# Attention score tiles in rounds of four over four row groups

## What was changed

`m` and `s` tiles are issued in rounds: one `scores` step on PE takes two `s` tiles and two `m` tiles, waits for the four banks of all of them, and then issues their matmuls part by part in turn. The distance between the `m` and the `s` tiles (`LEAD`, in rounds) is such that the four tiles of a round have four different heads, thus row groups. In attention 4 the `m` tiles are reordered for that, and its rounds have one or two `s` tiles. Banks: groups 20 to 23 (the last four of attention 3) get banks 1 to 6, and the rest of attention 3 goes from five banks to four; token work in those groups keeps bank 0. In attention 2 the two tiles of a step (`hf` 0 and 1) are issued as a pair with their matmuls in turn. The plan's widths and places of token work are changed with it. The arithmetic of each tile is the same.

```diff
+ROUNDS = {1: 4, 3: 32, 4: 6}
+LEAD = {1: 2, 3: 4, 4: 2}
+M_HEADS_4 = ((0, 2), (0, 3), (0, 0), (0, 1), (1, 2), (1, 3), (2, 2), (2, 3), (1, 0), (1, 1), (2, 0), (2, 1))
+def s_tiles(a, x):
+    if a != 4:
+        return [2 * x, 2 * x + 1]
+    return [x // 3 * 5 + i for i in ((0,), (1, 2), (3, 4))[x % 3]]
+def m_head(a, i):
+    return M_HEADS_4[i][1] if a == 4 else (i + 2) % 4
...
     if kind in ("m", "m_turn", "s"):
-        return (2, 3, 4, 5, 6) if attention(step[1]) == 3 else (3, 4, 5, 6)
+        return (1, 2, 3, 4, 5, 6) if 20 <= step[1] < 24 else (3, 4, 5, 6)
...
-    if kind in ("o_turn",):
-        return (0, 1) if attention(step[1]) in (2, 3) else (0, 1, 2)
+    if kind == "o_turn":
+        return (0, 1) if attention(step[1]) == 2 else (0,) if 19 <= step[1] < 24 else (0, 1, 2)
...
-    return (0, 1) if (s, b) in ((2, 1), (3, 0), (3, 1), (4, 0), (4, 1), (5, 0)) else (0, 1, 2)
+    return (0, 1) if (s, b) in ((2, 1), (3, 0), (4, 0)) else (0,) if (s, b) == (5, 0) else (0, 1, 2)
...
+def group_run(plan, a, start, first, then):
+    rounds, lead = ROUNDS[a], LEAD[a]
...
+    for c in range(-lead, 9 * rounds):
+        t, width = time(c), time(c + 1) - time(c)
+        gs, xs = c // rounds - 1, c % rounds
+        gm, xm = (c + lead) // rounds, (c + lead) % rounds
+        gi_s, gi_m = (a - 1) * 8 + gs, (a - 1) * 8 + gm
+        weighed = [("s", gi_s, i) for i in s_tiles(a, xs)] if gs >= 0 else []
+        maxima = [("m", gi_m, i) for i in (2 * xm, 2 * xm + 1)] if gm < 8 else []
+        tiles = [x for both in zip(weighed, maxima) for x in both] if len(weighed) == len(maxima) else maxima + weighed
+        plan.at(t, *tiles, ("scores", *tiles))
+        plan.at(t + 0.3 * width, *[("m_red",) + x[1:] for x in maxima], *[("exp",) + x[1:] for x in weighed])
...
@@ def topk_run
+                    plan.at(start + (v - 1.15) * step, ("c_score", gi, t, 0), ("c_score", gi, t, 1), ("c_scores", gi, t))
-                        plan.at(t0 - 1.6 * step, ("c_score", gi, t, hf))
...
@@ def make_plan
-    W = 56.0
+    R0, R1 = 2.6, 1.75
+    W0, W1 = ROUNDS[3] * R0, ROUNDS[3] * R1
     A3 = T + 0.1
-    end = group_run(plan, 3, A3, W, 0.1, 2.6)
-    plan.spread(token_slots(3, 1), A3 + 2, A3 + 2.6 * W)
+    end = group_run(plan, 3, A3, R0, R1)
+    plan.spread(token_slots(3, 1), A3 + 2, A3 + 2.6 * W0)
...
@@ def tensor_program
+        elif kind == "scores":
+            tiles = step[1:]
+            for tile in tiles:
+                for signal in g.emptied(*tile):
+                    since(pe, signal)
...
+            for j in range(4):
+                for tile in tiles:
+                    if j < parts_of(tile):
+                        into, left, right = operands(m, tile, j)
+                        last = nc.tensor.matmul(g.bank(*tile)[:, into], left, right, start=True, stop=True)
+                        if j == parts_of(tile) - 1:
+                            last.then_inc(m.m_mm if tile[0] == "m" else m.s_mm, 1)
...
+        elif kind == "c_scores":
...
+            for hh in range(2):
+                for hf in range(2):
+                    r = 2 * (gi % 2) + hf
+                    rows = slice(HW * r, HW * r + HW)
+                    last = nc.tensor.matmul(g.bank("c_score", gi, t, hf)[:, hh * C:hh * C + S2], m.q2[b][rows, u, t * P:(t + 1) * P],
+                                            m.kc[rows, u, hh, b, :], start=True, stop=True)
```

More of the change, by code:

```diff
@@ L232, in token_slots, with time @@
     return out
[L235 to L258, removed]
+def group_run(plan, a, start, first, then):
+    rounds, lead = ROUNDS[a], LEAD[a]
+    per = rounds // PV_STEPS[a]
+    turn = 5 * rounds
+    def time(c):
+        return start + first * (min(c, turn) + lead) + then * max(c - turn, 0)
+    for c in range(-lead, 9 * rounds):
[8 more added lines that the diff above has]
+        plan.at(t + 0.3 * width, *[("m_red",) + x[1:] for x in maxima], *[("exp",) + x[1:] for x in weighed])
+        if gm < 8 and xm == rounds - 1:
+            plan.at(t + 0.9 * width, *([("m_neg", gi_m)] if a == 3 else []), ("m_turn", gi_m), ("m_copy", gi_m), ("max_rows", gi_m))
+        if gs >= 0 and xs % per == per - 1:
+            d = xs // per
+            t1, width = time(c + 1), time(c + 2) - time(c + 1)
+            plan.at(t1 + 0.4 * width, ("pv", gi_s, d))
+            if (d + 1) % (PV_STEPS[a] // 2) == 0:
+                half = (d + 1) // (PV_STEPS[a] // 2) - 1
+                plan.at(t1 + 0.9 * width, ("o_copy", gi_s, half))
+                plan.at(t1 + 1.5 * width, ("o_turn", gi_s, half))
+                plan.at(t1 + 1.9 * width, ("o_norm", gi_s, half))
+    return time(9 * rounds)
@@ L298, in make_plan @@
                 ("load_gate", 1), ("load_out", 1), ("gate_out", 0), ("gate_out", 1)])
-    W = 13.0
+    R = 3.2
+    W = ROUNDS[1] * R
     plan.spread(mod, T + 0.4 * W, T + 2 * W)
-    plan.spread(token_slots(1, 1), T + 0.1, T + 3.2 * W)
+    plan.spread(token_slots(1, 1), T + 0.1, T + 3.0 * W)
     plan.at(T + 3.3 * W, ("load_w", "wa1"))
-    end = group_run(plan, 1, T, W, 0.4, 1.6)
+    end = group_run(plan, 1, T, R, R)
     ctx = [[("ctx_turn", 0), ("ctx_turn", 1)], [("ctx_copy", 0), ("ctx_copy", 1)]]
@@ L310, in make_plan @@
     plan.spread(ctx, T + 3.3 * W, T + 5.2 * W)
-    plan.spread(token_slots(2, 0), T + 5.4 * W, T + 8.6 * W)
+    plan.spread(token_slots(2, 0), T + 6.0 * W, T + 9.4 * W)
     step = 2.6
-    A2 = end + 2
+    A2 = end + 3
     half = 32 * step
@@ L328, in make_plan @@
     plan.at(T + 20, ("tails_set",))
-    W = 56.0
+    R0, R1 = 2.6, 1.75
+    W0, W1 = ROUNDS[3] * R0, ROUNDS[3] * R1
     A3 = T + 0.1
-    end = group_run(plan, 3, A3, W, 0.1, 2.6)
-    plan.spread(token_slots(3, 1), A3 + 2, A3 + 2.6 * W)
[L333 to L337, removed]
+    end = group_run(plan, 3, A3, R0, R1)
+    plan.spread(token_slots(3, 1), A3 + 2, A3 + 2.6 * W0)
+    plan.at(A3 + 2.65 * W0, ("load_w", "w1"), ("load_row", 6), ("load_row", 7), ("load_out", 5))
+    plan.spread(token_slots(4, 1), A3 + 3.2 * W0, A3 + 3.9 * W0)
+    plan.spread(token_slots(5, 0), A3 + 5.25 * W0, A3 + 5.25 * W0 + 2 * W1)
+    plan.at(A3 + 5.3 * W0 + 2.2 * W1, ("load_row", 8), ("load_out", 6))
+    R = 2.6
+    W = ROUNDS[4] * R
     A4 = end + 2 - W
-    end = group_run(plan, 4, A4, W, 0.4, 1.6)
-    plan.spread(token_slots(5, 1), A4 + W + 5, A4 + 4 * W)
-    plan.at(A4 + 4 * W, ("load_row", 9), ("load_out", 7))
+    end = group_run(plan, 4, A4, R, R)
+    plan.spread(token_slots(5, 1), A4 + W + 8, A4 + 4.2 * W)
+    plan.at(A4 + 4.3 * W, ("load_row", 9), ("load_out", 7))
     six = [[block_slots(6, b, n) for n in range(2)] for b in range(2)]
-    plan.spread(six[0][0][0], A4 + 5.6 * W, A4 + 7 * W)
-    plan.spread(six[0][0][1] + six[0][1][0][:0], end + 3, end + 38)
+    plan.spread(six[0][0][0], A4 + 6.2 * W, A4 + 7.4 * W)
+    plan.spread(six[0][0][1], end + 3, end + 38)
     plan.spread(six[0][1][0], end + 24, end + 37)
@@ L607, in place_of, with parts_of, operands @@
     return tiles[ATT_OF_STAGE[s], b, 2 * (u % 2) + odd][:, n * 512:(n + 1) * 512]
+def parts_of(tile):
+    kind, gi, i = tile
+    at = attention(gi)
+    if at == 1:
+        return 4
+    return min(3, TB - M_HEADS_4[i][0] * 3) if at == 4 and kind == "m" else 1
+def operands(m, tile, j):
+    kind, gi, i = tile
+    at, b = attention(gi), batch_of(gi)
+    u, odd = half_heads(gi)
+    q = m.q_of[at, b, gi % GB]
+    if kind == "m":
+        h = m_head(at, i)
+        rows = slice(HW * h, HW * h + HW)
+        if at == 1:
+            here = slice((i // 4 * 4 + j) * P, (i // 4 * 4 + j + 1) * P)
+            return slice(j * P, (j + 1) * P), q[rows, here], m.k_of[at, b, gi % GB][rows, here]
+        if at == 3:
+            t, kc = i // 8, i // 4 % 2
+            return slice(0, 512), q[rows, t * P:(t + 1) * P], m.k_of[at, b, gi % GB][rows, kc * 512:(kc + 1) * 512]
+        t = M_HEADS_4[i][0] * 3 + j
+        return slice(j * S2, (j + 1) * S2), q[rows, t * P:(t + 1) * P], m.kc[rows, u, odd, b, :]
+    if at == 1:
+        h, here = i % 4, slice((i // 4 * 4 + j) * P, (i // 4 * 4 + j + 1) * P)
+        rows = slice(HW * h, HW * h + HW)
+        return slice(j * P, (j + 1) * P), m.k_of[at, b, gi % GB][rows, here], q[rows, here]
+    if at == 3:
+        qc, kt, h = i // 32, i // 4 % 8, i % 4
+        rows = slice(HW * h, HW * h + HW)
+        return slice(0, 512), m.k_of[at, b, gi % GB][rows, kt * P:(kt + 1) * P], q[rows, qc * 512:(qc + 1) * 512]
+    qc, h = i // 5, i % 5 - 1
+    if h < 0:
+        return slice(0, 512), m.kt[:, u, odd, b, :], q[:, qc * 512:(qc + 1) * 512]
+    rows = slice(HW * h, HW * h + HW)
+    return slice(0, 512), m.kc[rows, u, odd, b, 0:P], q[rows, qc * 512:(qc + 1) * 512]
 def tensor_program(nc, pe, m, plan, g, a):
@@ L612, in tensor_program @@
         kind = step[0]
-        if step in plan.bank:
+        if step in plan.bank and kind not in ("m", "s", "c_score"):
             bank = g.bank(*step)
@@ L764, in tensor_program @@
                 last.then_inc(m.p_mm, 1)
```

(41 more changed lines are left out.)

## The program it belongs to

```python
# block 0
h = _self_attn(_ln(x) * (1 + sc_msa) + sh_msa)        # attention 1: windows of 128 tokens
x = x + h * g_msa
h = _topk_cross_attn(_ln(x) * (1 + sc_mca) + sh_mca)  # attention 2: 154 keys, softmax over the 16 best
x = x + h * g_mca
x = x + _swiglu(_ln(x) * (1 + sc_mlp) + sh_mlp) * g_mlp
# block 1
x = x + mha(h, h) + t_sa                              # attention 3: 1024 x 1024 scores for each head
x = x + mha(h, context_emb, mask) + t_ca              # attention 4: 154 keys
x = x + gelu(h @ w1 + b1) @ w2 + b2 + t_mlp

def mha(x, ctx, ...):
    scores = jnp.einsum('bqhd,bkhd->bhqk', q, k) / np.sqrt(HD)
    attn = jax.nn.softmax(scores.astype(jnp.float32), axis=-1)
    out = jnp.einsum('bhqk,bkhd->bqhd', attn, v)
```

## Baseline

| | |
|---|---|
| median of 3 runs | 2396.81 us (2392.38 to 2397.28) |
| profiled execution | 2378.54 us, span 2376.8 us |
| PE busy | 2245.9 us (94%), 9132 matmul instructions |
| PE weight loads | 1091.3 us (46%) |
| DVE busy | 916.9 us (39%) |
| ACT busy | 784.5 us (33%) |
| POOL busy | 258.2 us (11%) |
| chain that ended last | PE 87%, DVE 4%, ACT 4%, issue 3% |
| most of that chain | `m` tiles of attention 3 (L785) 17%, `s` tiles (L822) 16%, its PV (L862) 8% |

### Its profile

How to read it: one execution, slowest core, us unless ns; L and a number is a source line. 1 busy time by engine, 2 the same in 40 slices (tenths; PEclk the granted TensorE clock), 3 DMA queues, 4 the chain that set the end, 5 groups by cost and what they waited for, 6 DMA issues and landing times.

```text
span 2376.8 us, 25891 instructions
## 1 busy us (share of the span) xinstructions
PE 2245.9 (94%) x9132; PEld 1091.3 (46%) x9132; DVE 916.9 (39%) x2815; ACT 784.5 (33%) x1626; POOL 258.2 (11%) x504
## 2 busy tenths in 40 slices
PE   6999989999898999999999999999999998999998
PEld 4577866656465343343333333333323323555356
DVE  3322328768786653333233222243222212333021
ACT  2222226665656222422233222133222235233221
POOL 0010014434443100000010000010000000001020
PEclk9876767689999898996588555587555568798799
DMA  3010110000000000010000000000000000000000
GB/s 121 11 48 18 38 34 10 6 1 4 1 19 1 23 1 1 1 45 0 1 1 1 0 0 1 0 1 7 0 0 1 1 1 1 1 8 2 6 16 18
DMA packets 22096, 26.78 MB, mean 11 GB/s; under 512 B 4204, under 2 KB 19634, under 8 KB 21708
## 3 DMA queue, kind: packets, MB, share of 16 engines
q1 hardware_dynamic: 21059, 25.03, 3.3%
q10 hardware_dynamic: 909, 0.10, 0.0%
HBM read 21.58 MB, written 3.08 MB: 10 GB/s over the span
## 4 chain that ended last, share of the span: by engine, by line
PE 87%; DVE 4%; ACT 4%; issue 3%; POOL 1%; DMA 1%; another core or an unknown queue 0%; SPq 0%; ACTq 0%; DVEq 0%; POOLq 0%
PE bank L785 17%; PE bank L822 16%; PE bank L862 8%; PE bank L747 7%; PE bank L726 5%; PE bank L762 5%; PE bank L777 3%; PE bank L818 3%; PE bank L705 3%; PE bank L797 3%; PE bank L882 3%; PE bank L832 2%; PE bank L684 2%; PE bank L712 1%; PE bank L732 1%
## 5 line engine op out<-in xcount | busy, mean ns | idle before, releaser
L1042 ACT ACTIVATE pr<-bank 128x512 f32<-128x512 f32 x656 | 377.9, 597 | 1192.5 <-PE bank L822 779.6
L1255 DVE TENSOR_REDUCE part_max<-bank 128x1 f32<-128x512 f32 x512 | 330.3, 686 | 769.2 <-PE bank L785 769.1
L785 PE MATMUL bank<-slot 32*128 32x512 f32 x1024 | 477.7, 852 | 2.1 <-DVE part_max L1255 1.4
L822 PE MATMUL bank<-slot 32*128 32x512 f32 x1024 | 422.3, 899 | 0.0
L785 PEld LDWEIGHTS bank<-slot 32*128 32x128 f32 x1024 | 174.6, 258 | 251.1 <-issue 196.5
L822 PEld LDWEIGHTS bank<-slot 32*128 32x128 f32 x1024 | 109.5, 249 | 260.0 <-issue 184.1
L862 PE MATMUL bank<-pr,v 128*17 128x512 f32 x1024 | 195.1, 845 | 8.0 <-ACT pr L1042 8.0
L1305 POOL TENSOR_SCALAR var_eps<-mean_var 128x4 f32<-128x4 f32 x24 | 5.5, 227 | 1727.6 <-DVE mean_var L1219 1727.4
L747 PE MATMUL bank<-h_t,w_m 128*128 128x512 f32 x256 | 136.3, 658 | 6.5 <-ACT h_t L984 3.1
L882 PE MATMUL bank<-kc,slot 32*128 32x154 f32 x512 | 117.1, 354 | 4.6 <-ACT exp_all L1059 3.8
L1252 DVE TENSOR_REDUCE neg_max<-bank 128x4 f32<-128x512 f32 x64 | 44.0, 691 | 174.2 <-PE bank L777 173.7
(11 more groups left out here) (147 smaller groups left out, 2501.5 us busy)
## 6 DMA issues: line engine op xcount, KB each, us to landing
w_m<-in_L_xcond_w_m SPq DMA_DIRECT2D x1, 2048.0 KB, 8.0
w_m<-in_L_xcond_w_m SPq DMA_DIRECT2D x2, 1024.0 KB, 6.9
w<-in_L_xcond_w SPq DMA_DIRECT2D x2, 1024.0 KB, 6.5
w_ada<-in_L_xcond_w_ada SPq DMA_DIRECT2D x1, 1792.0 KB, 10.5
x_sb<-in_x SPq DMA_DIRECT2D x6, 256.0 KB, 6.8
res_row<-rows_dram SPq DMA_DIRECT2D x12, 128.0 KB, 3.3
out_x<-x_sb SPq DMA_DIRECT2D x6, 256.0 KB, 2.1
wa<-in_L_xcond_w_qkv SPq DMA_DIRECT2D x1, 768.0 KB, 7.8
```

The lines of the kernel that those rows point to most:

```text
L785: last = nc.tensor.matmul(bank[:, :], q[rows, t * P:(t + 1) * P], k[rows, kc * 512:(kc + 1) * 512], start=True, stop=True)
L822: last = nc.tensor.matmul(bank[:, :], k[rows, kt * P:(kt + 1) * P], q[rows, qc * 512:(qc + 1) * 512], start=True, stop=True)
L1042: nc.scalar.activation(m.pr[:, u % NPR, :], g.bank("s", gi, i)[:, :], ACT.Exp).then_inc(g.free("s", gi, i), 1)
L1255: nc.vector.tensor_reduce(m.part_max[:, slot, h * TB + i // 8, i // 4 % 2:i // 4 % 2 + 1], bank[:, :], axis=AX.X, op=ALU.max).then_inc(don ...
```

## Expected

PE was taken to set the end, busy 257.20 of 260 us in a stretch of attention 3. Savings of 300 us there, 55 in attentions 1 and 4 and 10 in attention 2 made 365 less: 2030 us, range 1900 to 2150.

## Measured

Faster: a run takes 25.9% less time than it did.

The changed kernel takes 1775.8 us (1769.84 to 1776.92, 4 runs) where the kernel before took 2394.6 us in the same comparison: a ratio of 0.7413, 95% interval 0.7391 to 0.7435. That is 619 us less; the forecast was 365 us less, 2030 us with a range of 1900 to 2150. The direction was right, the size was not, and the time lies outside the range.

A forecast was written before the change was run, and what follows sets the result against it.

The forecast's parts named there:

- That four tiles would run together: Score rounds on PE: four row groups overlap, estimated 2.1 us a round at the low clock, 1.1 at full.
- The step that failed is the clock: Attention 3, PE's granted clock of 0.58: two rounds take 7.2 us for 10.1 at the low clock; the main doubt.
- 300 us for attention 3: Third attention: 128 steps at 2.9 us each, 370 us, cut to 300 for full-clock stretches, token work and six banks.
- a fuller clock: PE's granted clock: a fuller one than assumed would bring the kernel's time to 1900 us.
- 5.2 us for two rounds at full clock: Attention 3 at full clock: two rounds with their waits take 5.2 us, about as now.
- The wait for all banks: Each round waits for four banks: some 1.5 us with handover, partly filled by PV and token products.
- The first and fourth attentions: Packing 128-column products in the first and fourth attention likewise saves 55 us more.
- The second attention: Pairs in attention 2 save about 10 us, since DVE is busy there most of the time.
- The strongest way to the other side: Tiles still run two at a time: round 4.1 us plus bank wait, kernel about 2535 us; slower had chance 0.05.

## Review

### Why the prediction was wrong in size

**The main cause of the outcome** is that the score tiles of attentions 1 and 3 now occupy four row groups of TensorE at once, where two by two they stood in the same group. That does two things: four tiles pass in 1.14 us in attention 3, and the granted clock goes from 0.69 to 0.95 in attention 3 and from 0.73 to 0.96 in attention 1. In the kernel before, changing nothing but the heads' order of the tiles for maxima in attention 3 brought this attention from 1217 to 774 us at a clock of 0.96, and the kernel to 1955.58 us. In the changed kernel, with everything kept but the four row groups of attentions 1 and 3, attention 3 took 1270 us at a clock of 0.65, and the kernel 2316.07 us.

**That four tiles would run together** was right. It was read from the trace of before: two tiles for weighing overlapped although a tile for maxima lay between them in the program, and PV's four products ended in 1.05 us. The four tiles take 1.14 us, the forecast was 1.1 at full clock. The Trainium skill, page "TensorE: Matmul & The Clock Gate", section "Measured speedup vs the span model", gives 3.07 times for four products of 32 rows and 512 columns. This case's traces agree: in the kernel whose score tiles took all 128 rows, tiles one after another at full clock started 0.86 us apart, and four would take 4 x 0.86 = 3.44 us, which is 3.0 times the 1.14 us that four tiles of 32 rows last.

**The step that failed is the clock.** The forecast named it as the main doubt, but kept it where it had been: the sum compared two rounds at the low clock, 7.2 us, with a step (eight score tiles and a PV product) of 10.1 us, and took 300 us for attention 3. It priced a fuller clock at 130 us more, 1900 us in all. Attention 3 gave 458 us and the kernel took 1775.8 us, because the clock rose with the packing: two rounds took 5.3 us with four banks and 4.1 us with six, at full clock. The forecast's 5.2 us for two rounds at full clock was right; that this is what would happen was missed. At full clock the old step would have been short too, as the kernel before shows at 1055 to 1058 us, where a PV, four tiles and the next product follow each other:

```profile
1055.43 1.05 PE L862 MATMUL bank<-pr,v 128*17 128x512 f32 x8
1056.42 1.13 PE L822 MATMUL bank<-slot 32*128 32x512 f32 x4
...
1058.34 1.99 PE L762 MATMUL bank<-w_m,hidden 128*128 128x256 f32 x8
```

From start to start PV takes 0.99 us and four tiles 1.92, so a step 4.8 us. A step of the kernel before with nothing but the heads' order changed took 4.3 us. Of the way there from 10.1 us, 5.3 us are thus the clock and then 0.5 the packing. With four banks and rounds the packing saves nothing of a step at full clock (5.3 against 4.8 us), since each round then waits for two reductions. As an estimate for the whole stage, 1217 us of nearly always busy PE at a clock of 0.69 would be 1217 x 0.69 / 0.95 = 884 us at 0.95: some 333 of the 458 us are the clock. The rest would be packing proper and token work in the pauses, which no run tells apart.

**A row that hinted at it** was in the trace of before. Its windows where the MLP's products, which use all rows, end (window, length, busy times, clock):

```profile
1054.00:1074.00 20.00, 20.00 (x95) 9.47 (x96) 6.30 (x10) 4.74 (x9) 0.00 (x0) 1.00 0.00 0
1074.00:1094.00 20.00, 20.00 (x81) 6.31 (x78) 8.92 (x15) 7.75 (x14) 0.00 (x0) 0.91 0.00 1
1094.00:1114.00 20.00, 20.00 (x53) 6.12 (x52) 6.31 (x10) 5.64 (x10) 0.00 (x0) 0.56 0.00 0
1114.00:1134.00 20.00, 20.00 (x49) 6.16 (x48) 5.02 (x11) 4.04 (x8) 0.00 (x0) 0.50 0.01 2
```

PE is busy all of the time in each, and the clock falls from 1.00 to 0.50 once only half-filling score tiles and PV are left. By itself this row did not show the cause; the two kernels above that changed only which row groups stand together did. So did a third, the kernel before with each score tile of attention 3 taking all 128 rows and none beside another: its clock there was 1.00, with PE busy 98% of the time. In attention 3, where the clock fell while PE was hardly ever idle, score tiles used half of the rows, and filling the rows gave twice: shorter work and a faster clock. The Trainium skill, page "TensorE: Matmul & The Clock Gate", section "What's actually happening", names two levels, 1.2 and 2.4 GHz, and says that they are set by how busy PE has been. The two levels are those of the rows, 0.50 and 1.00; that a busy PE would be at the full one does not hold here, as 20.00 busy us of 20 stand at 0.50, and the measurement decides.

**The wait for all banks** was forecast at some 1.5 us a round, partly filled by PV and token products. That was right: with four banks a round ends at 882.04 and the next starts at 883.54, 1.50 us later, with a PV of 1.05 us between them. What is left of it adds up in the changed kernel to 87.8 us in which PE waits for DVE's reductions ahead of score rounds. Waiting tile by tile instead made attention 3 19.5 us shorter. The Trainium skill, page "TensorEngine Tiling (Array Packing)", section "PSUM Bottleneck", says that copying out of PSUM may become the bottleneck once packing has sped up TensorE. This case's trace agrees in kind, with the 87.8 us.

**The first and fourth attentions** were forecast at 55 us together and gave 131.5 and 31.3. The first was mis-sized: packing 128-column products in turn brings 32 instructions to 1.17 us, and the clock from 0.73 to 0.96. It needs both halves of the change: with two row groups to a round the part up to attention 2 took 259.0 us, with four groups but the parts issued tile by tile 262.8, with both right 213.8, and before 345.3. The 31.3 us are those of the fourth attention with the last MLP; no run splits them.

**The second attention** was forecast at 10 us less and took 11.7 us more. Issuing its tiles one by one again at their old times, in the changed kernel, gave 1763.93 us, some 12 less than with pairs. The trap is that TensorE's busy time for these products fell (114.2 to 60.5 us) in a stage that it did not bound, while its waits for the exponentials that free the banks, of which a pair needs two of three, rose from 6.3 to 44.3 us.

**The strongest way to the other side**, that tiles would still run two at a time and the kernel take 2535 us, did not happen. What two at a time costs was measured, with two row groups to a round in attentions 1 and 3: 2316.07 us. That figure was too high mainly for two reasons: attention 3 lost 53 us against the kernel before and not 140, a round of it taking 3.79 us at the low clock and not 4.1, and the part up to attention 2 still gained 86 us, with rounds whose parts are issued in turn.

### What to carry to other kernels

When TensorE is hardly ever idle and its clock is still low, count how many of the array's rows work at once; reorder independent small products so that neighbours lie in different row groups, and cost the result at the full clock as well as at the low one. A reorder of heads alone gave 443 of the 458 us of the largest stage; the common wait for four banks was not needed there and cost 20. Products with several parts in one row group are best issued in turn with those of other groups (1.17 us against 2.82 here). Pairing in a stage that TensorE does not bound, with three banks for the pairs, can cost time, as it did here.

### What the runs showed of the hardware

In the kernel before, at 1114 to 1134 us, the clock was 0.50 with PE busy 20.00 of 20 us, in products of 32 rows that ran two at a time and PV. With the heads' order alone changed it was 1.00 with PE busy 59.87 of 60 us, in products of 32 rows that ran up to four at a time. With score tiles of all 128 rows that ran one at a time it was 1.00 over the 1179 us of attention 3. Pauses did not decide it: with PE idle for 130 of 1270 us and two row groups to a round the clock was 0.65.

By the recorded starts, a product can pass an earlier one of another row group. In the kernel before the program has an `m` tile between two `s` tiles, in the row group of the first. The four instructions of the two `s` tiles started from 1003.78 on and passed in 1.13 us, and those of both `m` tiles started after them:

```profile
1004.74 1.03 PE L785 MATMUL bank<-slot 32*128 32x512 f32 x4
...
1004.93 0.60 ACT L1042 ACTIVATE pr<-bank 128x512 f32<-128x512 f32 x1 [3.88 <-PE bank L822]
...
1005.84 0.60 ACT L1042 ACTIVATE pr<-bank 128x512 f32<-128x512 f32 x1 [0.30 <-PE bank L822]
```

Yet ACT could take the second `s` tile only at 1005.84, after a wait for PE, 0.91 us after the first. It looks as if that tile's end was signalled only behind the `m` tile that stands ahead of it in the program; no run tests this.

Such passing has a bound. Issued tile by tile, 32 instructions of four tiles, eight to each row group, took 2.82 us at the full clock, where issued in turn they took 1.17 us. How far ahead PE can reach is not shown.
